# Warm-up products, a third transposition bank, three groups turned within the projections, and the first two strips' values loaded before the stage boundary

## The chip, the cores and the metric

The kernel runs on one core of a Trainium2 chip. The metric is the device time of one execution in microseconds (us), and the median of several executions counts.

## What is computed

The input is x of shape (2, 64, 64, 128). Cut to what matters, the reference is:

```
x = x + conv_attn(group_norm(x))       # 7x7 neighbourhood attention, 4 heads, learned position bias
t = x as (2, 4096, 128)
t = t + linear_attention(layer_norm(t))            # elu+1 features, cumulative sums over the tokens
t = t + rnn(batch_norm(layer_norm(t) @ W.T))       # y = sigmoid(wx + y @ V.T), one token after the other

def conv_attn(x):
    q, k, v = split(x @ w_qkv + b_qkv)             # 4 heads of 32
    scores = q * 32**-0.5 . k (7x7 neighbours) + rpb
    return softmax(scores) . v (7x7 neighbours) @ w_proj + b_proj
```

The change touches the first layer alone: the group norm, the q, k, v projections and the beginning of the neighbourhood attention.

## The kernel before

Each engine has its instruction list written out by hand, and semaphores order the lists against each other. The work is cut into blocks; a block's engines all meet at its end before any of them begins the next one.

**First block (lines 344 to 662).** SyncE (SP) issues the load of an identity matrix and of x in 16 groups of 512 tokens, group 0 to 7 for the first image (batch 0) and 8 to 15 for the second. For each group TensorE transposes four 128x128 tiles into one PSUM bank (`turn`, L437), ScalarE copies the bank to `x_place` or `x_b` (`copy_x`, L513), and VectorE takes the statistics of the group norm from that copy (`statistics`, L583). Two PSUM banks alternate. When batch 0 has its statistics, VectorE, TensorE and ScalarE work out its scales in small steps (`moments_of`, `average`, `scales`, `root`), VectorE folds them into the weights `wn`, TensorE makes the shifted biases (`shift_biases`, L454 and L456), and VectorE adds the loaded biases to them (`biases`, L624 to L627). All 16 groups are turned before `shift_biases(0)` and the first projection.

Then TensorE runs `project(g)` for the 16 groups: q (L470), k (L473), v (L477). ScalarE takes q and k out of PSUM (`queries`, `keys`), VectorE takes v (`values`, L636) into one of four slots, and SP stores each group's v into a window map in DRAM with four DMAs (`store_values`, L281). Batch 1's scales are made between the projections. GpSimd (POOL) first issues the loads of the weights and biases, clears borders, and then builds the table of position biases from 35 small DMAs (L399, L405) and seven additions (L412, L424), and places the first keys and queries. Late in the block TensorE already computes the scores of strips 0 and 1 (`score`, L239), VectorE adds the bias table (`bias`, L250), and ScalarE takes the exponentials (`exponential`, L259).

**Second block (from L888).** The attention runs over 32 strips of 4 rows. A strip's TensorE work is: transposing the 20 remaining keys' probabilities (`turn_rest`, L967), which POOL has gathered (`gather`, L894), projecting an earlier strip's output (L998), the scores of the next strip but one, the weighing of the values (`weigh`, L1013 and L1019), turning an earlier strip's output (L976) and turning the next probabilities (`turn_main`, L984). `weigh` needs the values of its strip in SBUF: SP loads them back from the window map with one DMA for the first 124 keys (`v_main`, L1360) and four for the rest (`v_rest`, L1364), into one of two slots. From the third strip on, a load waits until the strip before last in that slot is weighed. SP's order at the start of this block is: load 0, store of group 14, load 1, store of group 15, load 2, load 3, and so on.

Everything after the attention (linear attention, batch norm and the recurrence) is a chain that starts when the strips are done, and is not touched.

Of the kernel before, what the change touches and what calls it, by code (L numbers as in the profile page):

```python
# [5 lines left out]
def neighborhood_attention_linear_attention_rnn_kernel(  # L6
# [71 lines left out]
    def column(v):  # L78
        return v.rearrange("(p a) -> p a", a=1)
# [9 lines left out]
    with ExitStack() as whole:  # L89
# [98 lines left out]
        with ExitStack() as layer0:  # L188
# [26 lines left out]
            negmax = x_place[:, PROBS:PROBS + 4 * NH].rearrange("p (n g h) -> p n g h", n=2, g=2)  # L215

# [54 lines left out]

            def store_values(sp, g):
# [12 lines left out]
            with ExitStack() as stage:  # L285
                sb = tensors(stage)
                pb = banks(stage)
                x_b = sb("x_b", [128, T])
# [19 lines left out]
                ps_t, ps_g = ps_s[0:2], ps_s[2]  # L308
# [8 lines left out]
                weights_in = sem("weights_in")  # L317
                x_in = [sem(f"x_in{g}") for g in range(NG)]
# [25 lines left out]
                with nc.Block() as block:  # L344
                    @block.sync
                    def _(sp):
# [21 lines left out]
                        for g in range(NG - 2):  # L368
                            sp.wait_ge(v_out, g + 1)
                            store_values(sp, g)  # L370

                    @block.gpsimd
                    def _(pool):
                        nc.gpsimd.memset(zeros[:], 0.0).then_inc(zero_set, 1)
                        pool.dma_start(wqkv[:], w_qkv).then_inc(weights_in, 16)
                        pool.dma_start(gm[:], group_mean).then_inc(weights_in, 16)
                        pool.dma_start(bqk[:, 0:1], column(b_qkv[0:C])).then_inc(weights_in, 16)
                        pool.dma_start(bqk[:, 1:2], column(b_qkv[C:2 * C])).then_inc(weights_in, 16)
                        pool.dma_start(bv[:], row(b_qkv[2 * C:3 * C]).partition_broadcast(128)).then_inc(weights_in, 16)
                        pool.dma_start(bp[:], row(b_proj).partition_broadcast(128)).then_inc(bp_in, 16)  # L380
# [4 lines left out]
                        for b in range(B):  # L385
                            for edge in (slice(0, PAD), slice(HP - PAD, HP)):
                                nc.gpsimd.memset(k_map[:, b, edge, :], 0.0).then_inc(k_border_set, 1)
                            for edge in (slice(0, PAD), slice(WP - PAD, WP)):
                                nc.gpsimd.memset(k_map[:, b, PAD:PAD + H, edge], 0.0).then_inc(k_border_set, 1)
                        nc.gpsimd.memset(v_rest[:], 0.0).then_inc(v_cleared, 1)  # L390
# [3 lines left out]
                            .then_inc(rpb_placed, 16)  # L394
                        pool.wait_ge(rpb_placed, 16)
# [32 lines left out]

                    @block.tensor
                    def _(pe):  # L430
                        def turn(g):
                            pe.wait_ge(x_in[g], 16)
                            if g >= 2:
                                pe.wait_ge(xt_ready, g - 1)
                            to = ps_t[g % 2][:].rearrange("p (i n) -> p n i", i=TG)
# [3 lines left out]
                            last.then_inc(transposed, 1)  # L439
# [1310 lines left out]
```

## Time and profile before

| what | us |
|---|---|
| median of 3 executions | 409.67 (408.26 to 410.98) |
| the profiled execution | 410.82 |
| its span in the trace | 409.0 |
| around the span | 1.82 |
| TensorE busy in the span | 385.4 (94%) |
| ScalarE, VectorE, GpSimd busy | 284.2, 283.8, 182.3 |

All times in the rows are counted from the start of the span. An engine's row gives its start, its length, the source line, the operation with its output and inputs, and in brackets the idle time before it and what ended it. An x4 behind a row says that four instructions are merged into it. The trace's chain of waits from the last instruction is only two steps long here (0.13 us), so the path has to be followed, from one engine's wait to the engine that ended it.

### The profile page before, as it was taken

To read this page: it belongs to the slowest core of one execution; us is meant where nothing else is said; L and a number is where in the kernel's file an instruction comes from. 1 tells how busy PE (TensorE), PEld (TensorE's weight loads), DVE (VectorE), ACT (ScalarE), POOL (GpSimd) and SP (SyncE) were. 2 spreads that over 40 slices of the span, in tenths; PEclk is the share of its full clock that TensorE was granted. 3 is DMA by queue.
4 is the path that set the end of the run, shared out by engine and by line. 5 is a ranking of instruction groups with operands and counts; after the bars stand their busy time and mean duration, and the time that the engine had idled before them with its cause. 6 is when DMAs were issued, how large, how long until landed. Compare 5 with 4: busy or idle time off the path is not lost. (4 is left out here: it accounts for less than half of the span.)

```text
span 409.0 us, 17486 instructions
## 1 busy us (share of the span) xinstructions
PE 385.4 (94%) x6815; PEld 317.1 (78%) x6815; DVE 283.8 (69%) x1289; ACT 284.2 (69%) x687; POOL 182.3 (45%) x292
## 2 busy tenths in 40 slices
PE   4799998699999999999988999999999989999996
PEld 3566665688989898888865887888878865499996
DVE  2753235479999999999985687686776999702334
ACT  3546566478888888888857667767667567577664
POOL 9595542445555565655274432523424386200000
PEclk9899999899999999999998999999999999999999
DMA  7975554777565656666500011010010129001234
GB/s 214 290 188 173 173 184 146 200 173 169 130 163 135 161 139 161 139 151 147 119 2 3 26 40 37 26 53 26 26 51 26 53 55 406 5 0 51 104 116 141
DMA packets 81090, 47.06 MB, mean 115 GB/s; under 512 B 22096, under 2 KB 76816, under 8 KB 80800
## 3 DMA queue, kind: packets, MB, share of 16 engines
q1 hardware_dynamic: 77952, 45.44, 40.2%
q0 software_dynamic: 1408, 0.71, 1.1%
q10 hardware_dynamic: 1696, 0.53, 0.6%
q8 instruction: 13, 0.21, 0.2%
q14 instruction: 21, 0.17, 0.1%
HBM read 29.34 MB, written 17.08 MB: 114 GB/s over the span
## 5 line engine op out<-in xcount | busy, mean ns | idle before, releaser
L259 ACT ACTIVATE x_place<-x_place 128x140 f32<-128x140 f32 x256 | 84.2, 400 | 19.4 <-DVE x_place L250 17.8
L250 DVE CUSTOM_DVE_ANT_0 x_place<-ps_s,bias_tab 128x140 f32<-128x140 f32 x256 | 59.5, 298 | 3.7 <-PE ps_s L239 3.7
L929 POOL TENSOR_SCALAR states<-states 128x512 f32<-128x512 f32 x15 | 22.4, 1494 | 65.1 <-ACT states L1272 65.1
L894 POOL COPY probs_rest<-x_place 128x80 f32<-128x80 f32 x64 | 16.4, 256 | 61.5 <-ACT x_place L259 61.5
L239 PE MATMUL ps_s<-k_now,q_now 32*32 32x140 f32 x2112 | 36.8, 290 | 0.0
L984 PE MATMUL ps_key<-ident,x_place 128*124 128x128 f32 x256 | 33.9, 276 | 1.1 <-PEq L344 1.1
L1013 PE MATMUL ps_o<-v_rest,rest_t 80*32 80x132 f32 x512 | 28.9, 288 | 4.7 <-issue 3.8
L1019 PE MATMUL ps_o<-v_main,main_t 124*32 124x33 f32 x2048 | 31.1, 197 | 0.0
L1019 PEld LDWEIGHTS ps_o<-v_main,main_t 124*32 124x32 f32 x2048 | 31.1, 112 | 0.0
L270 POOL COPY k_now<-key_place 128x700 f32<-128x700 f32 x32 | 24.6, 768 | 13.4 <-POOLq L344 13.4
L984 PEld LDWEIGHTS ps_key<-ident,x_place 128*124 128x124 f32 x256 | 29.4, 141 | 1.3 <-issue 1.2
L239 PEld LDWEIGHTS ps_s<-k_now,q_now 32*32 32x32 f32 x2112 | 23.8, 103 | 7.4 <-issue 0.2
L1398 DVE COPY main_t<-ps_key 124x512 f32<-124x512 f32 x32 | 22.1, 692 | 10.5 <-PE ps_key L984 7.2
L636 DVE TENSOR_TENSOR value_place<-ps_v,bv_n 128x512 f32<-128x512 f32 x16 | 11.1, 691 | 25.0 <-PE ps_v L477 25.0
L1125 PEld LDWEIGHTS ps_s<-value_place 128*128 128x128 f32 x128 | 20.5, 192 | 8.1 <-issue 8.0
L1465 DVE SCALAR_TENSOR_TENSOR states<-states 128x512 f32<-128x512 f32 x16 | 11.1, 691 | 22.2 <-ACT states L1272 22.2
L1125 PE MATMUL ps_s<-value_place 128*128 128x129 f32 x128 | 24.9, 276 | 0.5 <-issue 0.5
L1126 PE MATMUL ps_s<-key_place,states 128*128 128x129 f32 x128 | 24.7, 275 | 0.0
L1618 DVE TENSOR_TENSOR res<-ps_s,chunked 128x256 f32<-128x256 f32 x16 | 6.8, 425 | 24.2 <-PE ps_s L1185 24.2
L921 POOL TENSOR_TENSOR res<-res,bp 128x256 f32<-128x256 f32 x32 | 23.5, 735 | 0.0
L1264 ACT ACTIVATE states<-ps_s 128x512 f32<-128x512 f32 x16 | 9.6, 597 | 18.8 <-PE ps_s L1049 18.8
L525 ACT ACTIVATE states<-ps_q,bqk_n 128x512 f32<-128x512 f32 x16 | 11.0, 685 | 16.0 <-PE ps_q L470 14.1
(215 smaller groups left out, 1104.4 us busy)
## 6 DMA issues: line engine op xcount, KB each, us to landing
v_main<-v_windows SPq DMA_DIRECT2D x32, 528.0 KB, 4.0
v_windows<-value_place SPq DMA_DIRECT2D x32, 132.0 KB
res<-in_x SPq DMA_DIRECT2D x16, 256.0 KB, 5.4
t_map<-res SPq DMA_DIRECT2D x16, 256.0 KB, 2.3
chunked<-t_map SPq DMA_DIRECT2D x2, 2048.0 KB, 9.5
out<-res SPq DMA_DIRECT2D x7, 512.0 KB, 2.7
v_windows<-value_place SPq DMA_DIRECT2D x32, 99.0 KB
v_rest<-v_windows SPq DMA_DIRECT2D x128, 16.5 KB, 3.3
```

Of the source, the lines that this page charges most:

```text
L239: last = nc.tensor.matmul(ps_s[h][j * Q:(j + 1) * Q, g * KEYS:(g + 1) * KEYS], q_now[hd, 1 - s, at, :], k_now[hd, 1 - s, :, at * QC:at * Q ...
L250: nc.vector.tensor_tensor_reduce(out=probs[:, n % 2, g, h, :], in0=ps_s[h][:, g * KEYS:(g + 1) * KEYS], in1=bias_tab[:, rows, g, h, :], sc ...
L259: last = nc.scalar.activation(probs[:, n % 2, g, h, :], probs[:, n % 2, g, h, :], ACT.Exp, bias=negmax[:, n % 2, g, h:h + 1], scale=-1.0)
L270: nc.gpsimd.tensor_copy(k_now[:, n % 2], k_map[:, b, r:r + KR, :]).then_inc(k_placed, 1)
L921: nc.gpsimd.tensor_tensor(res[:, t, :], res[:, t, :], bp[:].unsqueeze(1).broadcast_to([128, ST, C]), ALU.add)\
L929: nc.gpsimd.tensor_scalar(expo[:, s, 0, :], expo[:, s, 0, :], 1.0, None, ALU.min)\
L984: last = nc.tensor.transpose(ps_key[g][0:MAIN, h, :], probs[:, s, g, h, 0:MAIN], ident[:])
L1013: nc.tensor.matmul(out_w(g)[q, :], rest_t[:, 1 - s, g, q], v_rest[:, 1 - s, g * GBL + j, :], start=True, stop=False, tile_position=(0, j * Q))
L1019: last = nc.tensor.matmul(out_w(g)[q, hc], main_t[0:MAIN, 1 - s, g, h, q], v_main[0:MAIN, 1 - s, g * GBL + j, hc], start=False, stop=(h == ...
L1125: nc.tensor.matmul(n_bank(i), weights[:, s, i, :], v_one[:, s, i, :], start=True, stop=False)
L1126: last = nc.tensor.matmul(n_bank(i), qk_t[:, s, 0, i * 128:(i + 1) * 128], kv[:, s, i, :], start=False, stop=True)
L1398: nc.vector.tensor_copy(main_t[0:MAIN, m % 2, 1], ps_key[1][0:MAIN]).then_inc(main_out_v, 1)
```

## The change

1. **Head.** Three products of zeros with 384 columns (`idle_product`) run on TensorE before the first group, and one with 128 columns after each of the groups 0 to 7. The transpositions use three banks. Group 7 is turned twice, first into `ps_q`, from which VectorE takes its statistics without ScalarE's copy. Only 13 groups (`EARLY`) are turned before the first projection, and groups 13, 14 and 15 after `project(0)`, `(1)` and `(2)`. `average(0)` stands after group 10, before after group 11. On VectorE one group of batch 1 stands before `scales(0)`, before three, and four behind it, before five.
2. **Loads on POOL.** Only `gm` (the averaging matrix) is loaded at the start. `wqkv` is issued after the clearing of the borders, and the four bias loads after the table's load (L393 before). They have semaphores of their own (`mean_in`, `weights_in`, `bv_in`).
3. **Batch 1's scales.** `average(1)` moves from behind `project(1)` to behind `project(4)`, `scales(1)` from group 2 to 5, `root(1)` from 4 to 6, `shift_biases(1)` and `biases(1)` from 5 to 6.
4. **First values.** SP's first block now stores the groups 0 to 11 only, before 0 to 13, and loads the values of strip 0 after the store of group 10 and of strip 1 after that of group 11. `v_main`, `rest_t`, `o_n`, `o_t` and `probs_rest` now lie in `x_b` and `x_place`, so each load waits until the projections have read that part of `x_b` (`v_mm`). POOL gathers strip 0's remaining probabilities at the end of the first block. The second block begins on SP with the stores of groups 12 and 13.

```diff
-                ps_t, ps_g = ps_s[0:2], ps_s[2]
+                ps_t, ps_g = (ps_s[0], ps_s[1], ps_s[3]), ps_s[2]
+                EARLY = NG - 3
...
-                        for g in range(NG - 2):
+                        sp.sem_inc(v_in[1], BIASED)
+                        for g in range(FIRST_STORES):
                             sp.wait_ge(v_out, g + 1)
                             store_values(sp, g)
+                            if g >= FIRST_STORES - VS:
+                                n = g - (FIRST_STORES - VS)
+                                if n == 0:
+                                    sp.wait_ge(v_border_set, 16 * 4 * B)
+                                    sp.wait_ge(v_cleared, 1)
+                                    for i in range(VT):
+                                        sp.wait_ge(v_stored[0][i], 64 * (GB // VT))
+                                sp.wait_ge(v_mm, GB + 3 + 2 * n)
+                                load_values(sp, n)
...
+                            if g == GB - 1:
+                                turn_to(g, ps_q).then_inc(turned_twice, 1)
+                            turn_to(g, ps_t[g % 3]).then_inc(transposed, 1)
...
+                        pe.wait_ge(zero_set, 1)
+                        def idle_product(n):
+                            nc.tensor.matmul(ps_g[:, 0:n], zeros[:, 0:128], zeros[:, 0:n], start=True, stop=True)
+                        for i in range(3):
+                            idle_product(384)
                         pe.wait_ge(ident_in, 16)
-                        for g in range(NG):
+                        for g in range(EARLY):
                             turn(g)
-                            if g == GB + 3:
+                            if g < GB:
+                                idle_product(128)
+                            if g == GB + 2:
                                 average(0)
                         shift_biases(0)
                         for g in range(NG):
                             project(g)
+                            if EARLY + g < NG:
+                                turn(EARLY + g)
...
-                    sp.sem_inc(v_in[1], BIASED)
-                    sp.wait_ge(v_border_set, 16 * 4 * B)
-                    sp.wait_ge(v_cleared, 1)
-                    for n in range(STRIPS):
-                        if n % SB == 0:
+                    store_values(sp, NG - 4)
+                    store_values(sp, NG - 3)
+                    for n in range(VS, STRIPS):
+                        if n == SB:
                             for s in range(VT):
-                                sp.wait_ge(v_stored[n // SB][s], 64 * (GB // VT))
-                        load_values(n)
-                        if n < 2:
-                            store_values(sp, NG - 2 + n)
+                                sp.wait_ge(v_stored[1][s], 64 * (GB // VT))
+                        load_values(sp, n)
+                        if VS <= n < VS + 2:
+                            store_values(sp, NG - 2 + n - VS)
```

On SP, from the last stores of the first block over the boundary (the two branches): before, with L281 the stores, L1360 and L1364 a strip's load.

```order
L281 DMA v_windows<-value_place 8x8x396 x2
L344 UNCONDITIONAL_BRANCH
L1353 UNCONDITIONAL_BRANCH [waits barrier_Pool_Activation_PE_DVE_SP_release]
L1360 DMA v_main<-v_windows 128x8x132 [waits v_stored01,v_stored02,v_stored00,v_stored03,v_cleared,v_border_set]
L1364 DMA v_rest<-v_windows 16x8x33 x4
L281 DMA v_windows<-value_place 8x8x528 x2
L281 DMA v_windows<-value_place 8x8x396 x2
L1360 DMA v_main<-v_windows 128x8x132
```

The same place now, with L319 the stores, L298 and L302 a load (`x_b` holds `v_main`).

```order
L298 DMA x_b<-v_windows 128x8x132 [waits v_mm]
L302 DMA v_rest<-v_windows 16x8x33 x4
L386 UNCONDITIONAL_BRANCH
L1425 UNCONDITIONAL_BRANCH [waits barrier_Pool_Activation_PE_DVE_SP_release]
L319 DMA v_windows<-value_place 8x8x528 x2
L319 DMA v_windows<-value_place 8x8x396 x2
L319 DMA v_windows<-value_place 8x8x528 x2
L319 DMA v_windows<-value_place 8x8x396 x2
L298 DMA x_b<-v_windows 128x8x132 [waits weighed]
L302 DMA v_rest<-v_windows 16x8x33 x4
```

The load of strip 1 now stands ahead of the boundary, and behind it two stores stand ahead of the load of strip 2.

On TensorE, from group 12 of the transpositions (L437) to the first projection's q, k and v (L470 to L477): before.

```order
L437 MATMUL ps_s<-ident,res 128x32x4 [waits xt_ready,x_in12]
...
L437 MATMUL ps_s<-ident,res 128x32x4 [waits xt_ready,x_in13]
...
L437 MATMUL ps_s<-ident,res 128x32x4 [waits xt_ready,x_in15]
...
L454 MATMUL ps_s<-gshift,wqkv 128x1 [waits gn_step]
...
L456 MATMUL ps_s<-wqkv,gshift_cols 128x128
L470 MATMUL ps_q<-x_place,wn 128x4x128 [waits xt_ready,folded]
```

The same place now, with L502 the transpositions and L535 to L542 the projection.

```order
L502 MATMUL ps_s<-ident,res 128x32x4 [waits xt_ready,x_in12]
...
L519 MATMUL ps_s<-gshift,wqkv 128x1 [waits gn_step]
...
L521 MATMUL ps_s<-wqkv,gshift_cols 128x128
L535 MATMUL ps_q<-x_place,wn 128x4x128 [waits xt_ready,folded]
L538 MATMUL ps_k<-x_place,wn 128x4x128
L542 MATMUL ps_v<-wn,x_place 128x128 x4
L502 MATMUL ps_s<-ident,res 128x32x4 [waits xt_ready,x_in13]
```

The first projection follows group 12, and group 13 follows the first projection.

## Rows read from the trace of the kernel before

**Rows 1.** Timeline, TensorE, head of the span: start, length, line, operation, idle before.

```profile
3.97 1.09 PE L437 MATMUL ps_s<-ident,res 128*128 128x128 f32 x4 [3.97 <-DMA res<-in_x]
...
14.00 3.54 PE L437 MATMUL ps_s<-ident,res 128*128 128x128 f32 x16 [0.25 <-DMA res<-in_x]
17.38 0.28 PE L448 MATMUL ps_s<-moments,gm 128*128 128x2 f32 x2
...
21.35 1.02 PE L470 MATMUL ps_q<-x_place,wn 128*128 128x512 f32 x2
...
24.23 1.10 PE L470 MATMUL ps_q<-x_place,wn 128*128 128x512 f32 x2
```

**Rows 2.** Line L349, issues at 12.1 to 13.0: count, durations, landing times.

```profile
L349 SPq DMA_DIRECT2D res<-in_x x2: 834/834/835, 12.1 to 13.0; - x2
...
DMA to landing us min/median/max: 5.4/5.5/5.5
```

**Rows 3.** Line L349, the last two issues, at 13.9 and 14.7.

```profile
L349 SPq DMA_DIRECT2D res<-in_x x2: 792/813/834, 13.9 to 14.7; - x2
...
DMA to landing us min/median/max: 5.2/5.3/5.3
```

**Rows 4.** Timelines of VectorE and ScalarE around the first projection.

```profile
19.86 3.06 DVE L583 BATCH_NORM_STATS2 gstats<-x_b 128x6 f32<-128x512 f32 x5
...
23.40 0.69 ACT L525 ACTIVATE states<-ps_q,bqk_n 128x512 f32<-128x512 f32 x1 [1.92 <-DVE bqk_n L627]
```

**Rows 5.** Timeline, GpSimd, first block.

```profile
0.74 0.43 POOL L374 MEMSET zeros<- 128x396 f32 x1 [0.29 <-POOLq L1740]
...
11.19 0.53 POOL L393 DMA_DIRECT2D rpb_pad<-in_L_conv_rpb  x1 [0.43 <-DMA rpb_pad<-zeros]
16.25 18.86 POOL L399 DMA_DIRECT2D toeplitz<-rpb_pad  x32 [4.53 <-DMA rpb_pad<-in_L_conv_rpb]
...
53.81 1.98 POOL L424 TENSOR_TENSOR bias_tab<-bias_tab,toeplitz 128x840 f32<-128x840 f32 x1
```

**Rows 6.** Page, DMA issues: count, size, median us to landing.

```profile
bv<-in_L_conv_b_qkv POOLq DMA_DIRECT2D x1, 64.0 KB, 5.4
```

**Rows 7.** Timeline, TensorE, within the projections and at the second block's start.

```profile
46.44 0.71 PE L485 MATMUL ps_s<-ident,weights 128*128 128x128 f32 x5
46.98 1.02 PE L470 MATMUL ps_q<-x_b,wn 128*128 128x512 f32 x2
...
70.71 0.41 PE L967 MATMUL ps_turn<-ident,probs_rest 128*80 128x128 f32 x2 [0.69 <-POOL probs_rest L894]
71.05 1.12 PE L239 MATMUL ps_s<-k_now,q_now 32*32 32x140 f32 x64
75.23 0.67 PE L1013 MATMUL ps_o<-v_rest,rest_t 80*32 80x132 f32 x8 [3.06 <-issue]
...
80.66 0.43 PE L1013 MATMUL ps_o<-v_rest,rest_t 80*32 80x132 f32 x8
...
85.59 0.43 PE L1013 MATMUL ps_o<-v_rest,rest_t 80*32 80x132 f32 x8 [0.77 <-issue]
...
93.80 0.43 PE L1013 MATMUL ps_o<-v_rest,rest_t 80*32 80x132 f32 x8
```

**Rows 8.** Windows, TensorE: stretch, length, busy (instructions), granted clock, DMA share, GB/s.

```profile
14.00:14.50 0.50, 0.50 (x3) 0.50 1.22 296
...
76.00:76.50 0.50, 0.50 (x33) 0.50 0.82 205
```

**Rows 9.** Timeline, SyncE's queue, from the stores of the first block on.

```profile
24.98 40.50 SPq L281 DMA_DIRECT2D v_windows<-value_place  x56
69.17 0.39 SPq L1360 DMA_DIRECT2D v_main<-v_windows  x1
...
71.64 2.45 SPq L281 DMA_DIRECT2D v_windows<-value_place  x4
...
79.48 0.46 SPq L1360 DMA_DIRECT2D v_main<-v_windows  x1
```

More of the change, by code:

```diff
@@ L215, in neighborhood_attention_linear_attention_rnn_kernel @@
             negmax = x_place[:, PROBS:PROBS + 4 * NH].rearrange("p (n g h) -> p n g h", n=2, g=2)
+            AFTER = PROBS + 4 * NH
+            probs_rest = x_place[:, AFTER:AFTER + 4 * NH * REST].rearrange("p (n g k) -> p n g k", n=2, g=2)
+            x_b = sb("x_b", [128, T])
+            MAINS, RESTS, OUTS = VS * NB * VC, 4 * 128, 4 * C
+            v_main = x_b[:, 0:MAINS].rearrange("p (s j c) -> p s j c", s=VS, j=NB)
+            rest_t = x_b[0:NH * REST, MAINS:MAINS + RESTS].rearrange("p (n g q) -> p n g q", n=2, g=2)
+            o_n = x_b[:, MAINS + RESTS:MAINS + RESTS + OUTS].rearrange("p (n g c) -> p n g c", n=2, g=2)
+            o_t = x_b[:, MAINS + RESTS + OUTS:MAINS + RESTS + OUTS + 2 * QR * W].rearrange("p (n q) -> p n q", n=2)
+            v_in = [sem(f"v_in{i}") for i in range(VS)]
+            weighed = sem("weighed")
+            gathered = sem("gathered")
             pb = banks(whole)
@@ L270, in place_keys, with gather, load_values @@
                 nc.gpsimd.tensor_copy(k_now[:, n % 2], k_map[:, b, r:r + KR, :]).then_inc(k_placed, 1)
+            def gather(pool, n, g):
+                pool.wait_ge(exponentiated[g], n + 2)
+                last = nc.gpsimd.tensor_copy(probs_rest[:, n % 2, g, :].rearrange("p (h k) -> p h k", h=NH),
+                                             probs[:, n % 2, g, :, FIRST:KEYS])
+                if g == 1:
+                    last.then_inc(gathered, 1)
+            def load_values(sp, n):
+                b, r, s = n // SB, n % SB, n % VS
+                if n >= VS:
+                    sp.wait_ge(weighed, n - VS + 1)
+                win = v_windows[b, 1, r * QR, :]
+                sp.dma_start(v_main[:, s], bass.AP(win.tensor, win.offset,
+                                                   [[VC, 128], [HP * KC * VC, NB], [1, VC]]))\
+                    .then_inc(v_in[s], 16)
+                for h in range(NH):
+                    sp.dma_start(v_rest[h * REST + NEW:(h + 1) * REST, s, :, h * HC:(h + 1) * HC],
+                                 bass.AP(win.tensor, win.offset + MAIN * VC + h * HC,
+                                         [[VC, REST - NEW], [HP * KC * VC, NB], [1, HC]]))\
+                        .then_inc(v_in[s], 16)
+            FIRST_STORES = NG - 4
             def store_values(sp, g):
@@ L374, in _ @@
                         nc.gpsimd.memset(zeros[:], 0.0).then_inc(zero_set, 1)
[L375 to L380, printed above, removed]
+                        pool.dma_start(gm[:], group_mean).then_inc(mean_in, 16)
                         pool.wait_ge(zero_set, 1)
@@ L427, in _ @@
                             .then_inc(bias_built, 1)
+                        pool.sem_inc(gathered, 2)
+                        for g in range(2):
+                            gather(pool, 0, g)
                     @block.tensor
@@ L694, in neighborhood_attention_linear_attention_rnn_kernel @@
                 o_out = sem("o_out")
-                v_in = [sem(f"v_in{i}") for i in range(VS)]
                 projected = sem("projected")
```

96 lines of the change are left out of this document (44 added, 52 removed).

## Prediction, written before the changed kernel ran

> **What bounds the kernel now.** I read the page first: TensorE is busy 94% of the span, so the gain has to come from places where it stands still or runs slowly. The chain of waits is too short to help, so I followed TensorE's timeline. In the head it waits for groups of x and starts the first projection at 21.35 us [rows 1]. The last group of x is issued at 14.7 and lands 5.2 later, at 19.9 [rows 3]; turning it and the shifted biases take the 1.45 that remain. From 24.23 on the projections run one behind another. At the second block's start there are two waits: 0.69 us for POOL's gathering, and 3.06 us before the first weighing at 75.23 [rows 7]. The trace calls the latter "issue" because several semaphores are waited for at once, but SP's queue tells what it is: the values of strip 0 are issued at 69.17 only, after the boundary [rows 9]. A further wait of 0.77 stands at 85.59, for the load issued at 79.48. From there strips follow each other every 4.1 us (85.59 to 93.80 are two strips). The clock is the third thing: it is granted at 0.50, the 1.2 GHz level, in a stretch at 14.0 and again at 76.0 after the wait of 3.06 [rows 8]. Weighing 1 to weighing 2 takes 5.43 us instead of 4.1 for that reason.
>
> What follows the strips is a chain, so an earlier steady state of the strips should arrive at the end in full.
>
> **Part 1, the head.** (a) Three groups fewer are waited for. Group 12 is issued at 12.1 and lands 5.4 later, at 17.5 [rows 2]; group 15 lands at 19.9. The same steps follow the last turned group, so the first projection starts 2.4 us earlier if x arrives as before. (b) Four of POOL's loads leave the first microseconds for a place behind the table's load, and `wqkv` for one behind the memsets. How much x gains is not in the trace. Groups 12 to 15 land 0.8 apart (2.4 over three), while groups 0 to 12 took from about 3.9 [rows 1] to 17.5, 1.13 apart; so the other loads cost up to 12 x 0.33 = 4.0 us by group 12. `wqkv` and probably some of the small loads still fall ahead of group 12, so most of that stays. Bounds 0 and 2.4 (beyond which the scales of batch 0 end last), taken 0.6, near the lower end because the bytes don't go away. (c) The scales must keep up. From `average(0)` at 17.38 to the end of the scales at 19.86 are 2.5 us [rows 1, 4]. `average(0)` now follows group 10, which lands two groups before group 12, some 1.6 us, so the scales end about 0.9 us after group 12 lands and a little before its turn and the first projection need them. Group 7's second turn saves the copy of one group on this chain, which is not last. Worth 0. (d) The first projection then starts at 21.35 - 2.4 - 0.6 = 18.35. (e) Three turns move into the projections, where TensorE has no gaps. Five tiles took 46.98 - 46.44 = 0.54 [rows 7], so a group of four costs 0.43, together **+1.3**. ScalarE's three copies and VectorE's three statistics lie beside them; a group costs ScalarE two copies of 0.69 [rows 4] against 2.88 from one q to the next on TensorE [rows 1], so there is room.
>
> The idle products: 512 columns of the same kind take 1.02 with their modelled end [rows 1], so 384 take at most 0.77 at full clock and 1.5 at half. Three at half clock, from the end of the memset of zeros at 1.2 us [rows 5], end by 5.8; x's first group was there at 3.97 before. TensorE thus starts up to 1.9 late, but has the time: a turn plus a product of 128 columns (at most 0.26) is below the 0.8 at which groups land once the clock is at 2.4 GHz. Cost 0 if the clock rises early; if not, see the second rival.
>
> The clock at the first projection is open. The trace shows half clock at 14.0 [rows 8], where TensorE had just been turning groups as they landed, with 0.25 of waiting before the last [rows 1]. Groups 8 to 12 now come without idle products, so the same can fall on the first projection: 2.6 us of work, up to 1.3 more. The Trainium skill (TensorE: Matmul & The Clock Gate, section HAM oscillation) lays the fall to long idle gaps of TensorE; by it there would be no loss here, and this trace at 14.0 does not agree. I put nothing into the sum and the 1.3 into the range.
>
> Batch 1's scales keep their distance: the table switch of ScalarE now falls at group 6 instead of 4, with the same neighbours. Worth 0. POOL's table must come forward too: it ends at 53.81 + 1.98 = 55.8, just before the first scores need it. Four issues of 0.53 leave its list ahead of 11.19, so it moves by about 2.1 [rows 5], no less than TensorE does. SP issues as many DMAs in the first block as before (12 stores of four and two loads of five against 14 stores), which took 40.50 with gaps [rows 9]; it does not become last.
>
> Sum of part 1: -2.4 - 0.6 + 1.3 = **-1.7 us**, bounds -3.5 ((b) at 2.4) and +0.2 ((b) at 0 and the clock's 1.3).
>
> **Part 2, the boundary.** Positions here are those of before; part 1 shifts them all. Strip 0's values are there and its probabilities gathered, so `turn_rest` starts at 70.0, the scores at 70.35, and the first weighing at about 71.45 instead of 75.23. The wait of 3.06 goes, so does the fall of the clock, and the next weighings could come at 75.55, 79.65, 83.75 and 87.85. The last of these stands at 93.80 in the trace: a gain of up to 5.95.
>
> What is late next is SP. It begins the block with two stores of 2.45 each, 69.17 to 74.07, then load 2, store 14, load 3, store 15, load 4. A load takes as much issuing (71.64 - 69.17 = 2.47), so loads 2, 3 and 4 begin at 74.07, 78.97 and 83.87. A load that TensorE waited for took 85.59 - 79.48 = 6.1 us from issue to weighing [rows 7, 9]. By this the weighings 3, 4 and 5 come at 80.2, 85.1 and 90.0, and the gain is 93.80 - 90.0 = 3.8. After store 15 SP is ahead again. Bounds -3.8 and -5.95; I take **-4.2**, near the first, because 6.1 is the one load whose length TensorE really waited for, at this very place.
>
> **Sum.** -1.7 - 4.2 = -5.9. The profiled execution took 410.82, so 404.9; the median of the runs lies 1.15 below it, so **403.8 us** as a median.
>
> **Rivals.**
> - *The loads are hidden after all.* If a load behind stores lands in 5 us or less, the waits of part 2 vanish: -1.7 - 5.95 = -7.65, 402.0. For it: SP's weighed loads are not waited for in the steady state. Against: 0.77 at 85.59.
> - *The idle products delay the head.* If the clock does not rise until the turns are through, a turn takes 3.54 / 4 = 0.885 [rows 1] and a product about 0.5. From 5.8 on, eight groups at 1.4 and group 7 again end at 17.9, five more turns at 22.3, the shift at twice its length near 23.5. The first projection would be 2.2 late, part 1 +3.5, the sum -0.7: 409.0. With shorter products it is half of that. For it: in the trace the turns until 10 us run at that pace. Against: TensorE now works without a gap from 1.2 on.
> - *The bias loads come too late, and it is slower.* VectorE's `biases(0)` now waits for four loads behind the table's load, and behind this wait stand VectorE's values and the statistics of groups 13 to 15; ScalarE's first q waits too, and TensorE stops at `project(1)`. `bv` is issued at about 10.5 and took 5.4 to land [rows 6], so 16, with 3 us in hand. The first q starts at 23.40 before [rows 4]. The gain of 4.2 at the boundary is used up when it starts at 26.7 (two turns, 0.9, still add), that is if `bv` needs 16 us, three times its row. At 18 us it would be 411.7.
> - *The values don't come early.* Load 0 waits for stores of batch 0 and for `v_mm`; if SP's first block ran late, the block's end would wait for it and part 2 would shrink to some -2: 406.0. Against: SP's list ended before TensorE's in the trace (65.48 against the boundary at 69).
>
> **How the numbers follow.** Forecast (404.9 profiled, 403.8 median) 0.58; hidden loads 0.14; idle products 0.12; values not early 0.11; slower 0.05. From all but the last two kinds the range follows: 400.8 holds the hidden loads with part 1 at a better bound, 407.0 holds the late values and part of the idle products. A measurement of this kernel tells about 1% from no change, 4.1 us. Faster by over 1% are the forecast, the hidden loads and a little of the late values: 0.74. Within 1%: 0.21. Slower by over 1%: 0.05.
>
> **What would show it.** Right: first projection near 18.4; TensorE's first weighing follows the scores without a wait and at full clock; waits of 0.5 to 0.9 at the third to fifth weighing, with SP's loads issued behind stores; three turns of 0.43 within the projections. Wrong: a first projection after 20; half clock on the first projections; VectorE waiting for `bv`; SP's first block ending last; TensorE waiting for POOL's table at the first scores.

## The result, and the profile after

The changed kernel took 406.82 us (median of 20 runs, 404.61 to 408.86) against 409.26 of the kernel before in the same comparison: a ratio of 0.9941, 95% interval 0.9922 to 0.996, or 2.4 us less. The forecast was 5.9 less. The sign was right; the size was not. Ratios here and below compare runs of the chip's faster state alone, which leaves out five of e11's twelve runs and one of e4's six.

The profiled execution of the changed kernel took 404.61 us with a span of 402.8, which looks like the full forecast against 410.82. That is luck: it is the shortest of its 20 runs, and the profiled execution of before was a long one of its kind. The pair of traces shows where time went; how much the change is worth, only the medians tell.

TensorE's timeline of the changed kernel around the first projection (start, length, line, operation, idle before), to be read beside [rows 1]:

```profile
16.58 0.66 PE L502 MATMUL ps_s<-ident,res 128*128 128x128 f32 x4 [0.73 <-DMA res<-in_x]
...
17.75 1.02 PE L535 MATMUL ps_q<-x_place,wn 128*128 128x512 f32 x2
...
20.36 0.60 PE L502 MATMUL ps_s<-ident,res 128*128 128x128 f32 x4
20.79 1.02 PE L535 MATMUL ps_q<-x_place,wn 128*128 128x512 f32 x2
```

The first projection starts at 17.75 instead of 21.35, with x still what was late. A turn inside the projections costs 20.79 - 20.36 = 0.43. The same view at the start of the second block, beside [rows 7]:

```profile
66.54 1.06 PE L1058 MATMUL ps_key<-ident,x_place 128*124 128x128 f32 x8 [1.06 <-PEq L386]
67.44 0.38 PE L1041 MATMUL ps_turn<-ident,x_place 128*80 128x128 f32 x2
67.92 1.28 PE L253 MATMUL ps_s<-k_now,q_now 32*32 32x140 f32 x64
69.13 0.43 PE L1087 MATMUL ps_o<-v_rest,x_b 80*32 80x132 f32 x8
...
71.18 1.03 PE L1058 MATMUL ps_key<-ident,x_place 128*124 128x128 f32 x8 [0.74 <-ACT x_place L273]
...
76.16 0.30 PE L1087 MATMUL ps_o<-v_rest,x_b 80*32 80x132 f32 x1 [1.36 <-issue]
...
89.06 0.43 PE L1087 MATMUL ps_o<-v_rest,x_b 80*32 80x132 f32 x8 [0.99 <-issue]
```

The waits of 0.69 and 3.06 are gone, and the first weighing follows the scores. In their place stand three new ones: 0.74 before the transposes of strip 1, 1.36 in the middle of the second weighing, and 0.99 before the fifth. The one at 76.16 is odd: it stands between two products of the same group, where TensorE waits for no semaphore. From the block's start to the fifth weighing the time is 89.06 - 66.54 = 22.52, where before it was 93.80 - 68.95 = 24.85 [rows 7]. That distance is the measure of part 2 below, since it leaves the head out.

SP's queue in the second block, beside [rows 9]:

```profile
66.50 4.88 SPq L319 DMA_DIRECT2D v_windows<-value_place  x8
71.42 0.46 SPq L298 DMA_DIRECT2D x_b<-v_windows  x1
...
76.91 0.38 SPq L298 DMA_DIRECT2D x_b<-v_windows  x1
...
80.23 2.42 SPq L319 DMA_DIRECT2D v_windows<-value_place  x4
82.70 0.45 SPq L298 DMA_DIRECT2D x_b<-v_windows  x1
```

Load 4, issued at 82.70 behind a store, is weighed at 89.06. That is the late load that was forecast. The pause inside a group wasn't forecast at all.

### The profile page after: what moved, and what is told of

Read it like the earlier page. It is cut to its first block and busy times, and to the rows that moved or that the text cites. A ratio compares the mean times of both kernels' runs of the same rounds, so it can differ in the third digit from the quotient of the medians.

```text
span 402.8 us, 17539 instructions
## 1 busy us (share of the span) xinstructions
PE 385.3 (96%) x6841; PEld 317.5 (79%) x6841; DVE 284.5 (71%) x1289; ACT 284.4 (71%) x687; POOL 182.0 (45%) x292
## 5 line engine op out<-in xcount | busy, mean ns | idle before, releaser
L1003 POOL TENSOR_SCALAR states<-states 128x512 f32<-128x512 f32 x15 | 22.4, 1494 | 63.7 <-ACT states L1344 63.7
L288 POOL COPY x_place<-x_place 128x80 f32<-128x80 f32 x64 | 16.3, 255 | 64.8 <-ACT x_place L273 64.8
L1087 PE MATMUL ps_o<-v_rest,x_b 80*32 80x132 f32 x512 | 28.7, 284 | 3.2 <-issue 2.4
L1093 PE MATMUL ps_o<-x_b,main_t 124*32 124x33 f32 x2048 | 31.1, 196 | 0.0
L1093 PEld LDWEIGHTS ps_o<-x_b,main_t 124*32 124x32 f32 x2048 | 30.6, 110 | 0.1
L253 PEld LDWEIGHTS ps_s<-k_now,q_now 32*32 32x32 f32 x2112 | 23.9, 103 | 7.6 <-issue 0.3
L722 DVE TENSOR_TENSOR value_place<-ps_v,bv_n 128x512 f32<-128x512 f32 x16 | 11.1, 692 | 23.9 <-PE ps_v L542 23.9
L965 POOL TENSOR_SCALAR key_place<-res,ln_mean,ln_rstd 128x128 f32<-128x128 f32 x22 | 17.9, 824 | 8.1 <-PE ps_s L1211 3.3
```

The costliest lines, as they stand in the source:

```text
L253: last = nc.tensor.matmul(ps_s[h][j * Q:(j + 1) * Q, g * KEYS:(g + 1) * KEYS], q_now[hd, 1 - s, at, :], k_now[hd, 1 - s, :, at * QC:at * Q ...
L1003: nc.gpsimd.tensor_scalar(expo[:, s, 0, :], expo[:, s, 0, :], 1.0, None, ALU.min)\
L1087: nc.tensor.matmul(out_w(g)[q, :], rest_t[:, 1 - s, g, q], v_rest[:, 1 - s, g * GBL + j, :], start=True, stop=False, tile_position=(0, j * Q))
L1093: last = nc.tensor.matmul(out_w(g)[q, hc], main_t[0:MAIN, 1 - s, g, h, q], v_main[0:MAIN, 1 - s, g * GBL + j, hc], start=False, stop=(h == ...
```

## The experiments

Each run was also timed against the kernel before on the same chip. "Block to fifth" is the distance on TensorE from the second block's first transposes to the fifth weighing: 24.85 before, 22.52 in the changed kernel. In their repetitions it is 26.41 and 23.89, so one trace tells it to about 1.5 us only.

**e1_again, e1_base: both kernels once more, without an edit.**

> The changed kernel once more, unaltered, for a second trace. Theory A (the gain is what the strips show: fifth weighing 4.7 us earlier than before, and the rest of the 6.2 us between the two profiled spans is the stretch at half clock near 222 us that only the trace of before has): the fifth weighing comes again at 88 to 90 us, the span is 403 to 405 us and depends on how many stretches at half clock lie behind the strips. Theory B (the gain in the head and at the boundary itself differs from execution to execution, since the landing of x does): the first projection moves by 1 us or more against 17.75, and the fifth weighing with it.

> The kernel before, unaltered, for a second trace. Theory A: first projection at 21 to 22 us and fifth weighing at 93 to 94.5 us again; the half clock near 222 us need not come again, and without it the span is about 407.4. Theory B: the first projection or the fifth weighing moves by 1 us or more.

Measured: the changed kernel 407.13 (0.9935, 0.9909 to 0.9961), the kernel before 409.86 (0.9999, 0.9975 to 1.0024). So the gain of 2.4 stands. In the repetition of the changed kernel the pauses come back at the same two instructions, longer, and half clock follows. First TensorE's timeline, then the windows (stretch, length, busy of PE, PEld, DVE, ACT, POOL, granted clock, DMA share, GB/s), then the kernel before, repeated, from the block's start to its fifth weighing:

```profile
72.38 1.03 PE L1058 MATMUL ps_key<-ident,x_place 128*124 128x128 f32 x8 [1.56 <-issue]
...
77.64 0.30 PE L1087 MATMUL ps_o<-v_rest,x_b 80*32 80x132 f32 x1 [1.64 <-issue]
```

```profile
72.00:77.00 5.00, 3.62 (x125) 2.89 (x124) 3.03 (x20) 2.96 (x9) 1.96 (x5) 1.00 0.81 213
77.00:82.00 5.00, 4.36 (x82) 4.05 (x83) 1.46 (x7) 2.09 (x7) 0.59 (x2) 0.66 0.73 196
```

```profile
68.67 1.06 PE L984 MATMUL ps_key<-ident,x_place 128*124 128x128 f32 x8 [1.05 <-PEq L344]
...
95.08 0.43 PE L1013 MATMUL ps_o<-v_rest,rest_t 80*32 80x132 f32 x8
```

The same instructions twice speak against an accident of a transfer. What the first trace put down to ScalarE at 71.18 is "issue" here; ScalarE was only the last to have signalled. Block to fifth is 23.89, only 1 less than in the first trace of before, but 2.5 less than in its repetition, where half clock lasts 6.8 us of the stage instead of 3.4. The profiled executions of before took 410.82 and 411.92, above their median of 409.3, those of the changed kernel 404.61 and 406.62, below 406.8; so these distances overstate what the change is worth as a median.

**e2_head, e3_values: the two parts alone.** The head alone keeps the idle products, third bank, moved loads and moved turns; the values alone keep the joined buffers, early loads and early gathers.

> Only the head, the loads on GpSimd and batch 1's scales are changed; values are loaded and gathered as before. Theory A (both parts add): boundary 2.4 us earlier, 3 us of waiting before the first weighing and half clock behind it as before, fifth weighing near 91.4, ratio about 0.994. Theory C (the early boundary is lost again because SP's queue or the table is late): fifth weighing at 93 or later, ratio 0.998 or more.

> Only the values of the first two strips are loaded early and strip 0's probabilities gathered early; the head is as before. Theory A (both parts add): boundary at 68.9 us as before, first weighing at 71.5, fifth weighing near 91.5 instead of 93.8, ratio about 0.994. Theory C (the loads in the first block collide with the stores and late projections): boundary 1 us or more later than before, ratio 0.998 or more.

Measured: the head 408.2 (0.9968, 0.9946 to 0.9991), the values 408.1 (0.996, 0.9937 to 0.9983). The head starts its first projection at 17.65 and still waits 3.05 at 72.71. The values' timeline of TensorE, and the window behind its pause:

```profile
71.05 0.43 PE L1054 MATMUL ps_o<-v_rest,x_b 80*32 80x132 f32 x8
75.04 0.43 PE L1054 MATMUL ps_o<-v_rest,x_b 80*32 80x132 f32 x8
...
79.56 0.34 PE L1060 MATMUL ps_o<-x_b,main_t 124*32 124x33 f32 x8 [3.37 <-issue]
```

```profile
78.00:84.00 6.00, 4.44 (x57) 4.04 (x57) 1.30 (x5) 1.85 (x5) 0.27 (x2) 0.50 0.72 188
```

The first weighing stands where it was forecast, but TensorE then stops for 3.37 in the middle of the second, and half clock follows: block to fifth is 24.60, against 24.85, 26.41 and (head alone) 25.06 with late values. As a median the values alone are worth 1.6 (0.7 to 2.6).

**What the pauses are.** I counted every record of TensorE (weight loads, matmuls, semaphore and register instructions) from the span's start, and noted the number of each instruction from the second block's first transposes to the fifth weighing that starts over 0.45 us after the one ahead of it and waits neither for values nor for POOL's gather. (From start to start a pause reads up to 0.3 longer than the profile's idle.) Beside it stands the end of the last 16,384-byte packet on the trace's instruction queue before it:

```
run          instruction  pause us  goes on at  packet ends  difference
again of before    1729      1.35      87.35        86.14        1.21
values alone       1473      3.56      79.56        78.17        1.39
changed            1217      0.81      71.18        69.85        1.33
changed            1473      1.64      76.16        74.87        1.29
changed again      1217      1.63      72.38        70.88        1.50
changed again      1473      1.91      77.64        76.31        1.33
```

All are 193 + 256 k, whatever the instruction does. A packet of 16,384 bytes for 256 instructions is 64 bytes each, and TensorE goes on 1.2 to 1.5 us after the packet's end. The packet's end alone would not tell, since the wait for values at 75.23 in before also ended 1.2 after one; the fixed count does. So the theory was: these pauses are TensorE waiting for its own code. The rival was the prediction's: SP's loads behind the stores are all that is late.

**e4_pad24, e5_pad48: shift the code, change no work.**

```diff
-                        for i in range(3):
+                        for i in range(24):
+                            idle_product(1)
+                        for i in range(2):
                             idle_product(384)
```

> The changed kernel with 24 more products of one column (and one of 384 columns less) in TensorE's list before its first turn; everything behind them sits 24 products later in TensorE's code, and nothing else is changed. Theory (TensorE's stalls of 1.4 to 3.4 us in the first strips of the second block are waits for its own code, which comes in pieces of 16 KB): the stall that stood before the 24th product of the second weighing (76.16 in the changed kernel, 77.64 in its repetition) moves by 24 products to the end of the scores ahead of that weighing or to its first product, and it ends 1.1 to 1.6 us after the end of a 16 KB instruction packet. Rival (SP's late loads, or a wait for an engine): TensorE stops at the same product as before, or at the first product of a weighing only, where it waits for the values. Time 405.5 to 408 by both, so the place decides.

> As the run before with 48 products of one column (and two of 384 columns less). Theory: the same stall stands 48 products earlier than in the changed kernel, within the 32 products of the scores; a packet boundary that now falls into a stretch where TensorE waits for other engines anyway would cost nothing, so the time may be up to 1.5 us below or above 406.8. Rival: the place of the stall doesn't follow the code.

Measured: 415.92 (1.0125) and 423.7 (1.0334), far above what was expected. A one-column product costs some 0.46 us here (24 of them take 11), and the first projection comes at 25.77 and 35.53: the padding delayed the head. The places answer the question all the same. With 24, nothing stands at the old place in the second weighing (83.97 follows 79.98 without a pause), and TensorE pauses 1.38 in the scores of the next strip, at instruction 1729; the pause that was expected just ahead of the second weighing, at 1473, did not come. With 48 it pauses at 1473, as expected within the scores, and at 1729 and 1985. Block to fifth is 22.59 and 24.18. The pauses stay at the same numbers while the program moves past them. The rival falls as the only cause.

**e6_late_stores: the other suspect alone.** The stores of groups 12 to 15 leave the first loads of the block (the third argument picks two of a store's four DMAs):

```diff
-                    store_values(sp, NG - 4)
-                    store_values(sp, NG - 3)
...
                         load_values(sp, n)
-                        if VS <= n < VS + 2:
-                            store_values(sp, NG - 2 + n - VS)
+                        if 6 <= n < 6 + 8:
+                            store_values(sp, NG - 4 + (n - 6) // 2, (n - 6) % 2)
```

> The changed kernel with the stores of groups 12 to 15 taken out of the first three loads of the second block and put, two DMAs at a time, behind the loads of strips 6 to 13. Prediction's view (what is late next is SP): loads 2 to 5 are issued without a store ahead of them, the waits at the third to fifth weighing go, the fifth weighing comes at 69.2 + 4 x 4.1 = 85.6 instead of 89.06 to 90.89, and the time is 3 us less, near 404. Theory, code loading that is slowed by the stores' traffic: the stalls shrink to under 0.7 each and the fifth weighing comes at 86 to 87, the time near 405. Theory, code loading whatever the traffic: stalls of 1.3 to 1.6 stay within the weighings or scores of strips 1 to 3, the fifth weighing at 87 to 90, the time 406 to 407.

Measured: 404.97 (0.9884, 0.9841 to 0.9927). TensorE's timeline:

```profile
67.11 1.06 PE L1059 MATMUL ps_key<-ident,x_place 128*124 128x128 f32 x8 [1.06 <-PEq L387]
...
71.98 1.03 PE L1059 MATMUL ps_key<-ident,x_place 128*124 128x128 f32 x8 [1.23 <-ACT x_place L273]
...
76.96 0.30 PE L1088 MATMUL ps_o<-v_rest,x_b 80*32 80x132 f32 x1 [1.36 <-issue]
...
89.09 0.43 PE L1088 MATMUL ps_o<-v_rest,x_b 80*32 80x132 f32 x8
```

No weighing waits for values any more, but both pauses stay (1.30, 1.64 and a third of 0.46 from start to start, at 1217, 1473 and 1729), and block to fifth is 89.09 - 67.11 = 21.98. By the places and the fifth weighing that is the third case, code loading whatever the traffic, though the time is that of the second: with SP's lateness gone, the code alone leaves 22.0 of 22.5 (23.9 in the repetition).

**e7_no_idle: the idle products left out.**

```diff
-                        for i in range(3):
-                            idle_product(384)
...
-                            if g < GB:
-                                idle_product(128)
```

> The changed kernel without the idle products (neither the three of 384 columns nor the eleven behind or among the turns). If they are worth what they cost: the turns run at half the clock until after 10 us (0.85 to 0.9 each instead of about 0.66 apart), but x is still what is late, so the first projection comes at 17.7 to 18.3, and the time is within 0.5 of the changed kernel. If the clock of the first projections hangs on them: a stretch at half clock of 3.4 us over the last turns or the first projections, and 1 to 1.5 us more. TensorE's code is 11 products shorter, so by the theory of code loading its stall in the second weighing stands 11 products later.

Measured: 405.97 (0.992, 0.989 to 0.9951), first projection at 18.16, full clock there. The idle products are worth nothing that can be measured. The pause in the second weighing stands at 1473 again, which is now 11 products later in the program (three idle products and eight are gone); the loads of strips 3 and 4 come late (waits of 1.24 and 1.30), and block to fifth is 22.72.

**e8_align: shift the code by empty instructions.**

```diff
+                        nc.tensor.addr_align(256, offset=153)
                         for i in range(3):
                             idle_product(384)
```

> The changed kernel with about 88 empty instructions ahead of the idle products, so that every later instruction of TensorE lies 88 places later in its code; no work is added or moved. In the profiles so far every stall of TensorE without a releaser stood at its instruction 193 + 256 k (1217, 1473 or 1729 in the trace's count), which is 16 KB at 64 bytes each. Theory (code loading, one piece ahead): the boundary that was at 961, in the scores of strip 1, comes to stand before the block's end, so the stall before the transposes of strip 1 (71.18 in the changed kernel) vanishes; a stall of 0 to 1.4 us is left near the start of the second weighing and one of about 1 us in the scores after it, both again at 193 + 256 k plus the number of empty instructions recorded or not; 405.3 to 406.5, that is 0.5 to 1.5 less than the changed kernel. Rival (the stalls belong to places of the program or to SP's transfers, and the numbers are chance): the stalls stay before the transposes of strip 1 and before the 24th product of the second weighing, 406.5 to 407.5.

Measured: 410.69 (1.0031, 1.0004 to 1.0059), a miss. An empty instruction costs TensorE's sequencer 0.07 us: the first idle product starts at 7.65 instead of 1.22, for 88 of them. The first projection comes at 22.22 and runs at half clock (1.92 for what takes 1.02, granted clock 0.50). In the second block the pauses at 1217 and 1473 are gone and one of 1.09 stands at 1729, as expected; but now the loads behind the stores are waited for, 1.71 and 0.95 before the fourth and fifth weighing, and block to fifth is 22.46. With the early pauses of the code out of the way, SP takes the same time.

**e9_quiet: no transfers of SP while the code loads.** The loads of strips 2 to 5 are left out, so that these strips are weighed with the values of strips 0 and 1, and the stores of groups 12 to 15 go late as in e6 (not shown again).

```diff
-                        load_values(sp, n)
+                        if n < 6:
+                            sp.wait_ge(weighed, n - VS + 1)
+                            sp.sem_inc(v_in[n % VS], 2 * BIASED)
+                        else:
+                            load_values(sp, n)
```

> The changed kernel with the loads of strips 2 to 5 left out (SP only counts their semaphores up, so those strips are weighed with the values of strips 0 and 1), and the stores of groups 12 to 15 put behind the loads of strips 6 to 13: SP moves nothing from about 62 us to the load of strip 6, near 86. If a piece of code takes long because it waits behind SP's transfers, it now comes in time: no stall over 0.3 us at instructions 1217, 1473 and 1729, and the fifth weighing at 69.2 + 4 x 4.1 = 85.6. If loading takes that long by itself, stalls of 0.5 to 1.5 us stay at these instructions, and the fifth weighing comes at 87 to 88.5. By the prediction's view (SP alone is late) nothing is waited for: 85.6 as well, but then the stalls could not have stood at multiples of 256 instructions.

Measured: 403.92 (0.9869, 0.9827 to 0.9911). The view of the DMA queues from 62 to 80 us (queue, kind, packets, MB, share) shows three packets of code and the rest of strip 1's load, which is over by 66; the second view is TensorE's timeline:

```profile
q1 hardware_dynamic: 1460, 0.56, 12.1%
q8 instruction: 3, 0.05, 1.0%
```

```profile
67.03 1.06 PE L1059 MATMUL ps_key<-ident,x_place 128*124 128x128 f32 x8 [1.05 <-PEq L387]
...
71.79 1.03 PE L1059 MATMUL ps_key<-ident,x_place 128*124 128x128 f32 x8 [1.13 <-ACT x_place L273]
...
75.68 0.30 PE L1088 MATMUL ps_o<-v_rest,x_b 80*32 80x132 f32 x1 [0.27 <-issue]
...
87.33 0.43 PE L1088 MATMUL ps_o<-v_rest,x_b 80*32 80x132 f32 x8
```

Pauses of 1.20 at 1217 and 0.54 at 1473 stay, and block to fifth is 20.30. So the pauses need no traffic of SP. From instruction 1217 to 1473 are 3.88 us here, 4.98 in the changed kernel; the same number of instructions without a pause took 3.5 (e11). SP's traffic adds to the loading but doesn't cause it.

**e10, e11: late stores without idle products, then with the code shifted as well.** The second has `addr_align(256, offset=198)` ahead of the first turn, with 133 empty instructions.

> The late stores (as in the run with them) without the idle products: both edits kept what they gave, so 404.0 to 405.0; if the clock of the first strips needs the idle products or the shorter code moves a stall, 405 to 406.

> As the run before, with some 132 empty instructions in TensorE's list ahead of the first turn, where it waits for x anyway, so that a boundary of 256 instructions stands shortly before the second block. Theory: one of three stalls in the first strips goes, 1 us less than without: 403.0 to 404.3. Rival: the empty instructions delay the first turns by more than the wait for x hides, or the stalls don't follow the code: 404.3 to 406.

Measured: e10 405.28 (0.991, 0.9875 to 0.9946), with pauses of 2.30 at 1473 and 1.36 at 1729, block to fifth 22.38. e11 410.07 over twelve widely scattered runs (405.29 to 415.65), a ratio of 0.9939 (0.9896 to 0.9982). Its empty instructions hold the first turn back until 11.00 and the first projection until 22.00; why the runs scatter is not shown. The time is a miss. But block to fifth is 18.88, with one pause of 0.49 at 1729. Four strips at 4.1 and the 2.4 of the first scores are 18.8: nothing is waited for.

**e12, e13: the code shifted without a cost.** `max_nops=0` makes TensorE jump over the empty places. e12 is e11 with that, e13 the changed kernel with nothing else.

```diff
+                        nc.tensor.addr_align(256, offset=198, max_nops=0)    # e12
+                        nc.tensor.addr_align(256, offset=153, max_nops=0)    # e13
```

> The changed kernel with the late stores, without the idle products, and with TensorE's code moved by some 132 places as before, but the empty places are jumped over and not executed. Theory (code pieces and SP's stores are the whole of the missing gain of the second block): first projection at 17.8 to 18.3, 18.9 us from the block's start to the fifth weighing (22.5 in the changed kernel), so the fifth weighing at 85.6 to 86.1 and 401.2 to 402.2 in all. Rival (the calm start of the second block came from the late head, by which SP was further ahead): 21 to 22 us from the block's start to the fifth weighing, 404 to 405. If the jump costs some us in the head, the first projection shows it.

> The changed kernel with nothing but TensorE's code moved by 88 places, which are jumped over. Theory: the code's waits of 0.74 and 1.36 go, but SP's loads behind the stores of groups 12 to 15 are now what is late: waits of 0.9 to 1.7 before the fourth and fifth weighing, 22 to 22.6 us from the block's start to the fifth weighing as in the changed kernel, and 406 to 407. Rival (code alone is the missing gain): 19 to 20 us there, and 403 to 404.

Measured: **e12 401.62** (0.9797, 0.9774 to 0.982), all six runs within 401.46 to 401.76; e13 407.61 (0.9956, 0.9931 to 0.9981), a little over what was expected. SP's queue and TensorE's timeline of e12 in the second block, and TensorE's timeline of e13:

```profile
70.62 0.38 SPq L298 DMA_DIRECT2D x_b<-v_windows  x1
...
74.54 0.38 SPq L298 DMA_DIRECT2D x_b<-v_windows  x1
...
78.65 0.38 SPq L298 DMA_DIRECT2D x_b<-v_windows  x1
```

```profile
66.95 1.06 PE L1056 MATMUL ps_key<-ident,x_place 128*124 128x128 f32 x8 [1.05 <-PEq L387]
...
69.36 0.43 PE L1085 MATMUL ps_o<-v_rest,x_b 80*32 80x132 f32 x8
...
73.24 0.49 PE L1085 MATMUL ps_o<-v_rest,x_b 80*32 80x132 f32 x8
...
77.39 0.43 PE L1085 MATMUL ps_o<-v_rest,x_b 80*32 80x132 f32 x8
...
85.60 0.43 PE L1085 MATMUL ps_o<-v_rest,x_b 80*32 80x132 f32 x8
```

```profile
67.70 1.06 PE L1059 MATMUL ps_key<-ident,x_place 128*124 128x128 f32 x8 [1.05 <-PEq L386]
...
78.61 0.54 PE L253 MATMUL ps_s<-k_now,q_now 32*32 32x140 f32 x32 [0.81 <-issue]
...
84.43 0.43 PE L1088 MATMUL ps_o<-v_rest,x_b 80*32 80x132 f32 x8 [1.11 <-issue]
...
89.94 0.43 PE L1088 MATMUL ps_o<-v_rest,x_b 80*32 80x132 f32 x8 [1.32 <-issue]
```

In e12 the loads are issued 4 us apart, each behind the weighing that frees its place, and the weighings follow at 3.9 to 4.15; block to fifth is 18.65. Against e10, which differs in the shift alone, that is 3.7 less, and so is the median (401.62 and 405.28). In e13 the code's two early pauses are gone, one is left at 78.61 (with the 86 places jumped over it is 1729 again), and the loads are late at the fourth and fifth weighing: 22.24. Its first projection comes at 18.89, 0.6 to 1.2 later than in the other runs with the changed head, which may hide part of what the shift gives. So:

```
us from the second block's start to the fifth weighing
                          stores early          stores late
code boundaries as came   22.5 (23.9, 22.7)     22.0, 22.4
code shifted              22.2, 22.5            18.7, 18.9
```

The shifts of e4 and e5, chosen to move the pauses and not to avoid them, are not in the table.

Over all these runs 21 pauses of the kind above were found in 13 profiles, every one at 193 + 256 k (places jumped over counted) and 1.20 to 1.50 us after the end of a packet of code. One of them, in e5, falls on an instruction that waits for ScalarE too.

## Why the prediction was too high, point by point

- **Three groups fewer, loads moved: right.** First projection 17.75 (17.65 to 18.30 in the other runs with the same head) where 18.35 was forecast. The moved loads are worth 1.2 rather than 0.6 in this pair of traces; over all traces with the old head (20.84 to 21.35) and the new, 0.1 to 1.3, within the bounds given.
- **Three turns into the projections: right.** 0.43 each. Of the 3.60 gained at the first projection 2.41 are left at the block's start, so they cost 1.2; forecast 1.3. As a median the head alone is worth 1.3 (0.4 to 2.2), forecast 1.7.
- **Clock of the first projections: no loss in the changed kernel.** Full clock, with idle products or without (e7). The fall that the range allowed for came in e8 alone, behind the delayed head.
- **The first weighing: right.** 69.13, or 71.54 in before's positions; forecast 71.45. The wait of 3.06 was for the values, as read from SP's queue.
- **"What is late next is SP", and the -4.2 that rests on it: this step failed.** Block to fifth should have come to 24.85 - 4.2 = 20.65 and is 22.52, in the repetition 23.89; as a median the values alone are worth 1.6. SP's lateness was there but put too small: in the changed kernel load 4 is issued 82.70 - 66.54 = 16.2 after the block's start, not 14.9, and took 6.4 to the weighing, not 6.1. By e13, where the code's early pauses are gone, SP still leaves 22.24, with 15.7 and 6.6 (83.38 to 89.94). And a second thing was late at the same place that the prediction doesn't name: TensorE's code, which alone leaves 22.0 to 22.4. The two run side by side, and the first feeds on the second: load 3, at 76.91, waited 0.5 for the second weighing, which the pause at 76.16 held up. Against the 22.52 of the first trace either one taken away alone gives 0.1 to 0.5, and both together 3.9. The medians say the same less sharply: the shift alone gives nothing (0.9956 against the changed kernel's 0.9941), the late stores alone perhaps 2 us (0.9884, the intervals just overlap), both 5.9 (0.9797, without the idle products, which e7 found to be worth nothing). With both gone the upper bound of the prediction is reached: 24.85 - 18.65 = 6.2, against 5.95.
- **Why before didn't show it.** There the wait of 3.06 and the half clock behind it gave the loading time: two packets of code ended at 74.04 and 79.80, and TensorE came to instructions 1217 and 1473 only at 79.51 and 81.58. Its repetition does show one pause, of 1.35 at 1729. With the values early (e3) it came to 1473 before the packet. So a wait did take the place of the one removed, by a resource that none of the rivals named.
- **From 410.82 to a median by 1.15: not an error of mechanism, but a warning.** The two profiled executions lie 6.21 apart, so the profiled 404.61 meets the forecast's 404.9 by luck. Of the 6.21, 1.4 comes from after the fifth weighing (315.2 to the end before, 313.8 in the changed kernel). The traces with the old head (before, its repetition, the values alone) and e8 have a stretch of 3.4 us at half clock near 222; the changed kernel and its repetition don't. What causes it wasn't tried and stays open.
- **The rivals.** The loads were not hidden in the changed kernel; in e12, with the stores late and the code shifted, they are, and its 401.62 is near that rival's 402.0. Idle products that delay the head, bias loads that come too late (VectorE's `biases(0)` ran at 18.99 without a wait) and values that don't come early: none happened. POOL's table ended at 54.6 and VectorE waited 1.45 for it; TensorE did not.

## What to carry to other kernels

Before you remove a wait, look for what else becomes ready during it, the engine's own code included; two late things side by side are a maximum and not a sum, so taking away either one alone gives far less than both. Count instructions: pauses without a releaser at a fixed step of the instruction count point to code loading, and moving the code by places that are jumped over is a cheap test and here, with the late stores, a cheap cure. One pair of profiles can confirm a wrong sum; compare medians, and positions within a stage.

## What the runs showed of the hardware that was not expected

- TensorE's code comes in packets of 16,384 bytes, and it went on 1.2 to 1.5 us after the end of the one it paused for. With short products (256 instructions of the strips in about 3.5 us) it ran out: a piece took 3.9 us without SP's traffic (e9), 5.0 and 5.3 beside it (changed kernel and repetition, from 1217 to 1473). In the changed kernel's first block the packets end 16 to 19 us apart and nothing shows. From the third strip on TensorE's code is a loop over two strips, and after the packet that ends at 82.66 none ends until 202: what follows the first pass doesn't wait for code. The Trainium skill (Runtime: NRT & Kernel Launch, section Instruction fetch mechanics) gives the same block of 256 instructions and calls the cost of crossing it mostly hidden; these traces agree with the first, and measured 0.46 to 3.56 us each for the second where it was not hidden.
- An empty instruction costs TensorE's sequencer 0.07 us (88 took 6.4), while 131 places jumped over go with a first turn 0.5 later (e12 at 4.75, e10 at 4.28).
- A pause can be followed by half clock (0.66 over 77 to 82 in the repetition). In e12, where no pause over 0.3 is left in that stretch, the six runs lie within 0.3 us of each other; the changed kernel's 20 runs spread over 4.3.
